# Four cross-attention layers, two in flight: other places for layer 1's phases among the later layers'

## Chip, cores and metric

The kernel runs on one core of a Trainium2 chip. The metric is the device time of one execution in microseconds (us), taken as the median of several runs. Five engines work side by side and meet at semaphores: TensorE (PE, matrix products and transposes into PSUM), VectorE (DVE), ScalarE (ACT, activation functions), GpSimd (POOL) and SyncE (SP, which issues transfers here).

## The reference

A batch of 8 sequences (128 positions by 256 channels) goes through four blocks in float32:

```
x = L0(x, ctx)   # non-local block, 1x1 convolutions, batch norm: a product of small matrices
x = L1(x, ctx)   # 16 heads of width 8 over 256 columns, then mean and variance
                 # of the attended values rescale the instance-normed x
x = L2(x, ctx)   # layer norm, self-attention (16 heads), cross-attention (16 heads), MLP of 1024 with gelu
x = L3(x, ctx)   # RWKV block: five mixes, a scan over time with decay, group norm, gate, channel mix
```

Layer 1's attention is taken in two passes: scores whose row maxima are kept, and later the scores shifted by these maxima, their exponentials and the product with the values (and squared values).

## The kernel before, in words

The batch is cut into four pairs of samples. **Stage A** is layers 0 and 1 of one pair, **stage B** layers 2 and 3 of the pair before. `trips` writes three pieces for every engine: a walk of stage A alone for pair 0, a loop of three trips in which A of pair i and B of pair i-1 run together, and a last walk of B alone. A's tiles and PSUM banks (PA) are others than B's (PB), so the two only share the engines.

Each stage is a list of phases, PHASES_A and PHASES_B. An engine's code for a stage is a generator that yields a phase's name and then emits that phase's instructions. `order` puts the two lists together, and `walk` follows that one list for PE, DVE, ACT, POOL and SP. So every engine has a fixed order of instructions; an engine that waits in one phase can't go on to the next.

A's phases: "pg", "mt", "k", "bt", "y", "q" (layer 0 and the projections of layer 1; "k" and "q" end in splits into three bf16 parts on DVE and in transfers to and from DRAM that stack them into KS and QS); then 32 score phases ("s", b, h), called s below, each two matmuls of 256 columns on PE (L1054) and one maximum on DVE (L690), with three PSUM banks between them, so that PE can be at most three ahead; ("max", b), which turns the maxima and sends them through DRAM into QS; "norm" and "unit" (the instance norm of x); then 32 shifted phases ("t", b, h), called t, each two matmuls (L1079), one exponential on ACT (L509), with two banks between them, and after every fourth a group of 8 products with the values (L1093) and one copy by DVE (L729); ("o", b, q) turns the result; "var" and "x2" make the input of layer 2. PE and ACT wait at the end of "x2" until DVE has written X2.

B's phases: layer norm ("ln", i) and ("hat", i); "q" and "kv"; four attention units u (0 and 1 self, 2 and 3 cross), each with scores in two halves, exponentials, "norm", three "turn" phases (transposes, L1205), "ctx" (products with the values, L1214) and "tail"; the feed-forward ("ff", 0) to ("ff", 3) (L1228) and "ff2" (L1150); then layer 3: "xi", "tx", five "mix", "td1", "v3", "td2", "k3", "r3", "ruk", four "spread" (products with a selector, L1286, spread v over the state; the scans L921 on DVE read them), "g3", "sum" (L1297), "bonus" (O3, L932), "centre", "gvar", "og", "wo", ("ln", 4), ("hat", 4), "xk", "fr", "fv" (L964).

The order before comes from a table of five rows, each of which spreads a run of A's phases evenly over a run of B's:

```
after.setdefault(first + i * (last - first) // len(group), []).append(phase)
```

Of the kernel before, what the change touches and what calls it, by code (L numbers as in the profile page):

```python
# [66 lines left out]
def four_layers(nc, x, ctxt, kv_mask, self_mask, cross_mask, cols, rows, wa, ww_t, theta_w, wh, wo, w_ff1, w_ff2,  # L67
                w3, maa_w1, maa_w2, td_w1, td_w2, sel, gather, out):
    with ExitStack() as stack:
# [255 lines left out]
        AMONG = (("pg", "q", ("ln", 0), ("kv", 0)),
                 ("q", ("s", 0, 0), ("ctx", 0, 0), ("ctx", 0, 1)),
                 (("s", 0, 0), "norm", ("turn", 1, 0), ("ff", 3)),
                 ("norm", ("t", 0, 0), ("ff", 3), "ff2"),
                 (("t", 0, 0), None, "ff2", "fv"))
# [1061 lines left out]
```

How the kernel before makes its waits and increments, by code:

```python
        def link(eng, name, it, ins):  # L276
            chain_at[name] = chain_at.get(name, 0) + 1
            ins.then_inc(chain_sem[name], 1)
            eng.wait_ge(chain_sem[name], it * CHAIN[name] + chain_at[name])
# [78 lines left out]
        def sp_stage_a(sp, it):  # L359
            at = it * PAIR if isinstance(it, int) else sp.snap(it * PAIR)
            yield "pg"
            if not isinstance(it, int):
                sp.wait_ge(x2_ready, due(x2_ready, it, 0))
            sp.dma_start(CTX[:, :, :], ctxt[bass.ds(at, PAIR)].rearrange("b c n -> c b n")).then_inc(ctx_in, 16)
            sp.dma_start(X0[:, :, :], x[bass.ds(at, PAIR)].rearrange("b c n -> c b n")).then_inc(x0_in, 16)
            sp.dma_start(MASK8[:, :, :], kv_mask[bass.ds(at, PAIR)].partition_broadcast(P)).then_inc(mask_in, 16)
            yield "k"
            sp.wait_ge(mbias_ready, due(mbias_ready, it, 1))
            sp.dma_start(mask_dram, MBIAS[0:H1, :]).then_inc(mask_out, 16)
            sp.wait_ge(kp_ready, due(kp_ready, it, 1))
            for slot in range(K_SLOTS):
                sp.dma_start(k_dram[slot].rearrange("d h n -> h d n"), QKP[:, 1, slot % NSPLIT, :]).then_inc(k_out, 16)
            sp.wait_ge(mask_out, due(mask_out, it, 16))
            if isinstance(it, int):
                sp.wait_ge(ones_ready, 2)
            sp.dma_start(KS[ROW_MASK:ROW_MASK + 1, :, :], mask_dram.rearrange("(o h) n -> o h n", o=1)).then_inc(stack_in, 16)
```

## Time and profile before

| what | value |
|---|---|
| time, median of 3 runs | 1046.53 us (1043.53 to 1048.48) |
| the profiled execution's own time | 1048.29 us |
| its span, first to last instruction | 1046.5 us |
| PE busy | 684.6 us (65%) |
| DVE busy | 635.3 us (61%) |
| ACT busy | 352.8 us (34%) |
| POOL busy | 89.4 us (9%) |
| mean granted TensorE clock | 0.786 |
| chain that ended last | PE 55%, DVE 31%, issue 7%, ACT 4%, DMA 2% |

The span has five pieces: A alone to 119 us, three trips, and B alone from about 847 us. No engine is full over the whole; what bounds the kernel changes from phase to phase.

### The profile page before, as it was taken

To read this page: it belongs to the slowest core of one execution; us is meant where nothing else is said; L and a number is where in the kernel's file an instruction comes from. 1 tells how busy PE (TensorE), PEld (TensorE's weight loads), DVE (VectorE), ACT (ScalarE), POOL (GpSimd) and SP (SyncE) were. 2 spreads that over 40 slices of the span, in tenths; PEclk is the share of its full clock that TensorE was granted. 3 is DMA by queue.
4 is the path that set the end of the run, shared out by engine and by line. 5 is a ranking of instruction groups with operands and counts; after the bars stand their busy time and mean duration, and the time that the engine had idled before them with its cause. 6 is when DMAs were issued, how large, how long until landed. Compare 5 with 4: busy or idle time off the path is not lost.

```text
span 1046.5 us, 11490 instructions
## 1 busy us (share of the span) xinstructions
PE 684.6 (65%) x3880; PEld 478.7 (46%) x3880; DVE 635.3 (61%) x1249; ACT 352.8 (34%) x930; POOL 89.4 (9%) x84
## 2 busy tenths in 40 slices
PE   5358565657976566468886564757897554557854
PEld 3013454446464354346454453535565344445533
DVE  3471577885375477796356458796437557662373
ACT  2024343334333243433433134333532234433111
POOL 4000010000201010000101001010011001000200
PEclk9998787668698677868798776867889676778886
DMA  3750032000000132000000032000000000000000
GB/s 95 203 202 1 24 72 61 2 1 3 1 1 7 35 72 61 1 3 3 1 1 6 23 80 65 1 3 1 3 1 6 0 11 1 1 0 1 1 0 10
DMA packets 13579, 27.69 MB, mean 26 GB/s; under 512 B 2540, under 2 KB 11788, under 8 KB 12428
## 3 DMA queue, kind: packets, MB, share of 16 engines
q1 hardware_dynamic: 9168, 16.78, 6.7%
q10 hardware_dynamic: 3648, 9.55, 2.5%
q0 software_dynamic: 704, 0.59, 0.3%
q8 instruction: 35, 0.57, 0.2%
q14 instruction: 24, 0.20, 0.1%
HBM read 21.41 MB, written 5.51 MB: 26 GB/s over the span
## 4 chain that ended last, share of the span: by engine, by line
PE 55%; DVE 31%; issue 7%; ACT 4%; DMA 2%; SPq 0%; POOL 0%; ACTq 0%; DVEq 0%
PE PB L1136 6%; PE PB L1150 6%; PE PB L1205 5%; DVE AREA_B L840 4%; DVE MX L831 4%; PE PB L1228 3%; PE PA L1093 3%; PE PB L1214 3%; DVE AREA_B L825 3%; PE PB L1196 3%; PE PA L1079 3%; PE PB L1297 3%; DVE MX L690 2%; PE PA L1054 2%; DVE AREA_B L852 2%
## 5 line engine op out<-in xcount | busy, mean ns | idle before, releaser
L565 ACT ACTIVATE AREA_B<-AREA_B,NMX 128x128 f32<-128x128 f32 x256 | 99.0, 388 | 105.9 <-DVE NMX L832 105.7
L1205 PE MATMUL PB<-ident,AREA_B 128*128 128x128 f32 x256 | 61.2, 417 | 110.0 <-DVE AREA_B L852 110.0
L690 DVE TENSOR_REDUCE MX<-PA 128x2 f32<-128x512 f32 x128 | 83.9, 684 | 43.5 <-PE PA L1054 42.8
L1205 PEld LDWEIGHTS PB<-ident,AREA_B 128*128 128x128 f32 x256 | 51.9, 224 | 116.4 <-DVE AREA_B L852 115.3
L509 ACT ACTIVATE AREA_A<-PA 128x512 f32<-128x512 f32 x128 | 71.2, 594 | 88.8 <-PE PA L1079 87.8
L1054 PE MATMUL PA<-KS,QS 73*128 73x256 bf16 x256 | 63.5, 358 | 41.3 <-DMA QS<-q_parts 18.1
L1079 PE MATMUL PA<-QS,KS 76*128 76x256 bf16 x256 | 52.6, 325 | 12.1 <-ACT AREA_A L509 9.7
L1054 PEld LDWEIGHTS PA<-KS,QS 73*128 73x128 bf16 x256 | 24.5, 117 | 69.5 <-DVE MX L690 35.0
L1196 PE MATMUL PB<-AREA_B 32*128 32x128 f32 x512 | 43.8, 326 | 18.1 <-DVE X L786 17.0
L729 DVE COPY OT<-PA 128x256 f32<-128x256 f32 x32 | 13.5, 421 | 66.6 <-PE PA L1093 66.5
L1136 PE MATMUL PB<-XI,W 128*128 128x256 f32 x64 | 28.8, 628 | 37.4 <-DVE AREA_B L915 24.4
L1196 PEld LDWEIGHTS PB<-AREA_B 32*128 32x128 f32 x512 | 37.8, 224 | 26.0 <-DVE X L786 19.0
L565 ACT ACTIVATION_READ_ACCUMULATOR AREA_B<-AREA_B,NMX 128x1 f32 x256 | 47.7, 186 | 0.0
L1129 PE MATMUL PB<-ident,SX 128*128 128x128 f32 x80 | 18.3, 370 | 43.3 <-DVE SX L771 43.3
L831 DVE TENSOR_REDUCE MX<-AREA_B 128x4 f32<-128x512 f32 x64 | 43.7, 682 | 1.1
L1079 PEld LDWEIGHTS PA<-QS,KS 76*128 76x128 bf16 x256 | 22.6, 106 | 46.7 <-ACT AREA_A L509 24.4
L852 DVE TENSOR_TENSOR AREA_B<-AREA_B,RR 128x512 f32<-128x512 f32 (+1 forms) x48 | 41.7, 870 | 1.6
L1093 PE MATMUL PA<-AREA_A,VV 128*32 128x256 f32 x512 | 42.3, 462 | 0.0
L1136 PEld LDWEIGHTS PB<-XI,W 128*128 128x128 f32 x64 | 19.9, 326 | 45.2 <-DVE AREA_B L915 26.3
L921 DVE TENSOR_TENSOR_SCAN AREA_B<-WS,AREA_B 128x256 f32<-128x256 f32 x64 | 38.9, 671 | 0.3
L1228 PE MATMUL PB<-LNT,W 128*128 128x256 f32 x128 | 37.5, 454 | 1.9 <-DVE LNT L776 1.9
L437 POOL TENSOR_TENSOR AREA_B<-AREA_B,LNT 128x512 f32<-128x512 f32 x16 | 20.1, 1264 | 211.7 <-DVE AREA_B L891 211.3
(223 smaller groups left out, 1398.0 us busy)
## 6 DMA issues: line engine op xcount, KB each, us to landing
KS<-k_parts SPq DMA_DIRECT2D x12, 384.0 KB
QS<-q_parts SPq DMA_DIRECT2D x12, 384.0 KB
k_parts<-AREA_A SPq DMA_DIRECT2D x20, 128.0 KB, 2.4
W<-in_w_ff_dram ACTq DMA_DIRECT2D x2, 1024.0 KB, 12.2
W<-in_w_dram ACTq DMA_DIRECT2D x1, 2048.0 KB, 16.7
q_parts<-AREA_A SPq DMA_DIRECT2D x12, 128.0 KB, 2.4
WH<-in_wh_dram ACTq DMA_DIRECT2D x1, 1536.0 KB, 6.6
CTX<-in_ctxt_dram SPq DMA_DIRECT2D x4, 256.0 KB, 2.8
```

The source lines that it names most:

```text
L509: nc.scalar.activation(PT[:, u % (2 * G), :, :], PA[:, u % 2, :], ACT.Exp).then_inc(t_exp, 1)
L565: last = nc.scalar.activation(SM[:, h, :], SM[:, h, :], ACT.Exp, bias=NMX2[:, h:h + 1], accum_out=RS2[:, h:h + 1])
L690: v.tensor_reduce(MX[:, b, :, h], PA[:, u % 3, :].rearrange("p (q k) -> p q k", q=2), AX.X, ALU.max).then_inc(s_max, 1)
L831: step(v.tensor_reduce(MX2[:, hs], SM[:, hs, :], AX.X, ALU.max))
L1054: last = mm(PA[:, u % 3, q * N:(q + 1) * N], QS[0:K_SCORES, h, o:o + 128], KS[0:K_SCORES, h, b * N:(b + 1) * N], start=True, stop=True)
L1079: last = mm(PA[:, u % 2, k * N:(k + 1) * N], KS[0:K_SHIFTED, h, o:o + 128], QS[0:K_SHIFTED, h, b * N:(b + 1) * N], start=True, stop=True)
L1093: last = mm(PA[32 * g:32 * g + 32, 2 + t % 2, 0:N], VV[:, 2 * b + k, VC * hh:VC * hh + 32], PT[:, (b * H1 + hh) % (2 * G), k, :], start=(k ...
L1136: last = mm(PB[:, bank, e * T:(e + 1) * T], w(c, e), src(c), start=(c == 0), stop=(c == 1))
L1150: last = mm(PB[:, bank, b * N:(b + 1) * N], src(c, b), w(c), start=(c == 0), stop=(c == n - 1))
L1196: last = mm(PB[:, g, t * C:(t + 1) * C], QT[32 * g:32 * g + 32, t, b * C:(b + 1) * C], KT[32 * g:32 * g + 32, t // 2, b * C:(b + 1) * C], ...
L1205: last = tr(PB[:, h // 4, (h % 4) * C:(h % 4 + 1) * C], SM[:, h, :], ident[:, :])
L1228: last = mm(PB[:, o // 2, (o % 2) * T:(o % 2 + 1) * T], W1[:, c, o * P:(o + 1) * P], LNT[:, c, :], start=(c == 0), stop=(c == 1))
```

## The change

Only the table AMONG and the function `order` that reads it change. Each row of the new table is a count and a phase of B: so many of A's next phases stand behind that phase, on all engines alike. No instruction is added, removed or changed, and the order within A and within B stays.

```
-        AMONG = (("pg", "q", ("ln", 0), ("kv", 0)),
...
+        AMONG = ((2, ('ln', 0)), (1, ('hat', 0)), (1, ('norm', 0)), (1, ('turn', 0, 2)), (1, ('score', 1, 0)),
...
         def order():
...
-            after = {}
-            for a0, a1, b0, b1 in AMONG:
-                group = PHASES_A[PHASES_A.index(a0):PHASES_A.index(a1) if a1 else None]
-                first, last = PHASES_B.index(b0), PHASES_B.index(b1)
-                for i, phase in enumerate(group):
-                    after.setdefault(first + i * (last - first) // len(group), []).append(phase)
-            return [x for i, phase in enumerate(PHASES_B) for x in [("B", phase)] + [("A", p) for p in after.get(i, [])]]
+            left, after = list(PHASES_A), {}
+            for n, phase in AMONG:
+                after[phase] = [left.pop(0) for _ in range(n)]
+            assert not left and set(after) <= set(PHASES_B) | {None}
+            return [("A", p) for p in after.get(None, [])] + [
+                x for phase in PHASES_B for x in [("B", phase)] + [("A", p) for p in after.get(phase, [])]]
```

Where A's phases stand behind B's in a trip, before and now:

| A's phases | before | now |
|---|---|---|
| bt, y, q | hat 0, q 0, ctx 0 0 | norm 0, turn 0 2, score 1 0 |
| s 0 0 to s 0 15 | turn 1 0 to turn 2 1, about one per phase | three at hat 1 and q 1, four in unit 2, seven in unit 3, two at ln 2 |
| max 0, s 1 0 to s 1 15, max 1, norm | turn 2 2 to ff 1, norm at ff 3 | 2 s at hat 2, then 3, 2, 5 and 4 behind ff 0 to ff 3, with max 1 and norm |
| unit; t 0 0 to t 0 19 | unit at ff 3, t from ff2 to td2 | unit and 2 t at ln 3, 5 t at hat 3, the rest from tx to td2 |
| o 0 0, o 0 1 | k3, r3 | k3, r3 |
| t 1 0 to t 1 19 | ruk to ln 4, one or two per phase (t 1 0 at r3) | 2 at ruk, 1 at spread 0 1, 7 at spread 1 0, 6 at spread 1 1, 2 at g3, 2 at bonus |
| o 1 0, o 1 1, var, x2 | hat 4 (both o), xk, fr | centre, gvar, og, ln 4 |

**TensorE at the transposes of attention unit 1** before (L1205 the transposes of "turn", L1054 a phase s, L1214 the first "ctx"; the lines of the changed file stand two higher from here on):

```order
66 L1205 MATMUL PB<-ident,AREA_B 128x128 x8
67 L1049 ISA
68 L1054 MATMUL PA<-KS,QS 128x256 x2
69 L1203 REGISTER_ALU
70 L1205 MATMUL PB<-ident,AREA_B 128x128 x4
71 L1054 MATMUL PA<-KS,QS 128x256 x2
72 L1203 REGISTER_ALU
73 L1205 MATMUL PB<-ident,AREA_B 128x128 x4
74 L1054 MATMUL PA<-KS,QS 128x256 x2
75 L1209 REGISTER_ALU
76 L1214 MATMUL PB<-AREA_B,V 32x128 x8
```

The same place now:

```order
66 L1207 MATMUL PB<-ident,AREA_B 128x128 x8
67 L1205 REGISTER_ALU
68 L1207 MATMUL PB<-ident,AREA_B 128x128 x4
69 L1205 REGISTER_ALU
70 L1207 MATMUL PB<-ident,AREA_B 128x128 x4
71 L1211 REGISTER_ALU
72 L1216 MATMUL PB<-AREA_B,V 32x128 x8
```

The score phases are gone from unit 1; the maxima that answer to them are gone from DVE's list at the same place.

**TensorE in the feed-forward** before (L1228 is "ff", L1062 the transposes of ("max", 1)):

```order
174 L1228 MATMUL PB<-LNT,W 128x256 x4
175 L1051 REGISTER_ALU
176 L1054 MATMUL PA<-KS,QS 128x256 x2
177 L1228 MATMUL PB<-LNT,W 128x256 x4
178 L1058 REGISTER_ALU
179 L1060 ISA
180 L1062 MATMUL PA<-ident,MX 16x128 x2
181 L1228 MATMUL PB<-LNT,W 128x256 x8
182 L1150 MATMUL PB<-W,AREA_B 128x256 x16
```

And now, from ff 0 to ff 1 (the two gaps behind hold five and four more pairs):

```order
147 L1230 MATMUL PB<-LNT,W 128x256 x4
148 L1056 MATMUL PA<-KS,QS 128x256 x2
149 L1053 REGISTER_ALU
150 L1056 MATMUL PA<-KS,QS 128x256 x2
151 L1053 REGISTER_ALU
152 L1056 MATMUL PA<-KS,QS 128x256 x2
153 L1230 MATMUL PB<-LNT,W 128x256 x4
```

One score phase stood between ff 0 and "ff2" before; 14 stand there now.

**TensorE at layer 3's spread and gate** before (L1286 is "spread", L1136 "g3", L1297 "sum", L1079 a phase t, L1093 its products with the values):

```order
221 L1286 MATMUL PB<-V,SEL 128x256 x4
222 L1079 MATMUL PA<-QS,KS 128x256 x2
223 L1286 MATMUL PB<-V,SEL 128x256 x4
224 L1079 MATMUL PA<-QS,KS 128x256 x4
225 L1286 MATMUL PB<-V,SEL 128x256 x4
226 L1079 MATMUL PA<-QS,KS 128x256 x2
227 L1087 REGISTER_ALU
228 L1089 REGISTER_ALU
229 L1093 MATMUL PA<-AREA_A,VV 32x256 x8
230 L1136 MATMUL PB<-XI,W 128x256 x4
```

And now:

```order
219 L1288 MATMUL PB<-V,SEL 128x256 x4
220 L1081 MATMUL PA<-QS,KS 128x256 x10
221 L1089 REGISTER_ALU
222 L1091 REGISTER_ALU
223 L1095 MATMUL PA<-AREA_A,VV 32x256 x8
224 L1081 MATMUL PA<-QS,KS 128x256 x4
225 L1288 MATMUL PB<-V,SEL 128x256 x4
226 L1081 MATMUL PA<-QS,KS 128x256 x4
227 L1095 MATMUL PA<-AREA_A,VV 32x256 x8
228 L1081 MATMUL PA<-QS,KS 128x256 x6
```

Seven phases t stand ahead of the last spread and six, with two groups of products, between it and "g3"; before, two and one of them stood there.

## Rows read from the trace of the kernel before

**Rows 1.** Busy time by windows (start:end, length, then engines): trip 2, last walk.

```profile
core 0: us, PE busy (x) PEld busy (x) DVE busy (x) ACT busy (x) POOL busy (x), PEclk, DMA share, GB/s
362.55:605.08 242.53, 165.51 (x971) 118.83 (x971) 158.32 (x315) 88.45 (x233) 20.47 (x19) 0.77 0.08 20
847.50:1046.50 199.00, 118.98 (x638) 92.51 (x636) 109.16 (x203) 59.33 (x184) 16.27 (x13) 0.75 0.01 2
```

**Rows 2.** The same view: six stretches of trip 2.

```profile
362.55:405.29 42.74, 28.74 (x190) 22.63 (x190) 29.67 (x61) 17.88 (x62) 4.93 (x4) 0.74 0.28 63
405.29:481.03 75.74, 43.98 (x316) 33.05 (x316) 63.80 (x121) 26.53 (x101) 6.32 (x5) 0.73 0.06 12
481.03:499.74 18.71, 17.41 (x73) 14.06 (x72) 9.29 (x23) 7.90 (x13) 0.00 (x0) 0.86 0.01 3
499.74:536.85 37.11, 32.99 (x173) 18.45 (x171) 12.96 (x36) 16.29 (x29) 6.32 (x5) 0.77 0.00 1
536.85:563.30 26.45, 20.81 (x110) 16.91 (x109) 21.13 (x32) 5.62 (x11) 2.90 (x5) 0.94 0.03 6
563.30:605.08 41.78, 21.58 (x117) 13.73 (x115) 21.48 (x47) 14.23 (x20) 0.00 (x0) 0.76 0.08 21
```

**Rows 3.** The same view: stretches of the last walk.

```profile
880.90:942.75 61.85, 31.89 (x252) 26.74 (x252) 43.96 (x86) 26.44 (x101) 6.33 (x5) 0.71 0.00 1
942.75:960.41 17.66, 16.00 (x64) 13.13 (x64) 0.54 (x2) 6.41 (x11) 0.00 (x0) 0.90 0.00 1
```

**Rows 4.** Timeline of TensorE at the start of trip 2 (start us, us).

```profile
371.26 0.70 PE L1022 MATMUL PA<-AT,THW 64*128 64x256 f32 x2 [0.51 <-DVE AT L667]
...
373.22 1.89 PE L1143 MATMUL PB<-LNT,WH 128*128 128x256 f32 x8
...
374.94 1.03 PE L1035 MATMUL PA<-X,BT 128*128 128x256 f32 x4
```

**Rows 5.** Timeline of VectorE, attention units 0 and 1, trip 2.

```profile
397.03 0.43 DVE L652 CAST AREA_A<-AREA_A 128x512 bf16<-128x512 f32 x1 [2.08 <-ACT AREA_A L483]
...
405.29 1.29 DVE L825 SCALAR_TENSOR_TENSOR AREA_B<-PB,SMASK 128x512 f32<-128x512 f32 x2 [1.38 <-PE PB L1196]
```

**Rows 6.** Groups by line, VectorE, trip 2.

```profile
L690 DVE TENSOR_REDUCE MX<-PA 128x2 f32<-128x512 f32 x32 | 21.5, 686 | 9.2 <-PE PA L1054 8.9
```

**Rows 7.** Groups by line, TensorE, trip 2.

```profile
L1054 PE MATMUL PA<-KS,QS 73*128 73x256 bf16 x64 | 14.9, 338 | 7.8 <-DVE X L786 3.4 <-DVE MX L690 3.1 <-issue 1.2
```

**Rows 8.** Timeline of TensorE, feed-forward of trip 2.

```profile
481.72 3.75 PE L1228 MATMUL PB<-LNT,W 128*128 128x256 f32 x8 [0.38 <-DVE LNT L776]
...
492.46 7.17 PE L1150 MATMUL PB<-W,AREA_B 128*128 128x256 f32 x32 [0.93 <-ACT AREA_B L578]
```

**Rows 9.** Timeline of ScalarE, around phase ln 3 of trip 2.

```profile
501.00 1.28 ACT L519 ACT_TABLE_LOAD   x1
502.60 1.28 ACT L509 ACT_TABLE_LOAD   x1
```

**Rows 10.** Timeline of ScalarE, layer 1 alone, first walk.

```profile
74.89 1.08 ACT L509 ACTIVATE AREA_A<-PA 128x512 f32<-128x512 f32 x2 [0.21 <-PE PA L1079]
76.19 1.08 ACT L509 ACTIVATE AREA_A<-PA 128x512 f32<-128x512 f32 x2 [0.21 <-PE PA L1079]
```

**Rows 11.** Timeline of TensorE, layer 3's spread and gate, trip 2.

```profile
540.75 1.89 PE L1286 MATMUL PB<-V,SEL 128*128 128x256 f32 x8
...
551.67 3.38 PE L1136 MATMUL PB<-XI,W 128*128 128x256 f32 x8 [5.64 <-DVE AREA_B L915]
```

**Rows 12.** Timeline of VectorE, from the bonus to the output, trip 2.

```profile
563.30 0.69 DVE L932 TENSOR_TENSOR O<-PB,V 128x512 f32<-128x512 f32 x1 [3.41 <-PE PB L1297]
...
599.56 0.69 DVE L964 SCALAR_TENSOR_TENSOR R<-R,PB 128x512 f32<-128x512 f32 x1 [2.19 <-PE PB L1150]
```

**Rows 13.** The same view, same work, last walk.

```profile
1013.16 0.69 DVE L932 TENSOR_TENSOR O<-PB,V 128x512 f32<-128x512 f32 x1 [3.56 <-PE PB L1297]
...
1042.49 0.69 DVE L964 SCALAR_TENSOR_TENSOR R<-R,PB 128x512 f32<-128x512 f32 x1 [7.81 <-PE PB L1150]
```

More of the change, by code:

```diff
@@ L322, in four_layers @@
         assert len(set(PHASES_A)) == len(PHASES_A) and len(set(PHASES_B)) == len(PHASES_B)
-        AMONG = (("pg", "q", ("ln", 0), ("kv", 0)),
[L326 to L329, printed above, removed]
-        def order():
-            after = {}
-            for a0, a1, b0, b1 in AMONG:
-                group = PHASES_A[PHASES_A.index(a0):PHASES_A.index(a1) if a1 else None]
-                first, last = PHASES_B.index(b0), PHASES_B.index(b1)
-                for i, phase in enumerate(group):
-                    after.setdefault(first + i * (last - first) // len(group), []).append(phase)
-            return [x for i, phase in enumerate(PHASES_B) for x in [("B", phase)] + [("A", p) for p in after.get(i, [])]]
+        AMONG = ((2, ('ln', 0)), (1, ('hat', 0)), (1, ('norm', 0)), (1, ('turn', 0, 2)), (1, ('score', 1, 0)),
+                 (2, ('hat', 1)), (1, ('q', 1)), (1, ('norm', 2)), (2, ('turn', 2, 2)), (1, ('ctx', 2, 1)),
+                 (1, ('exp', 3, 0)), (1, ('exp', 3, 1)), (2, ('turn', 3, 2)), (1, ('ctx', 3, 0)), (2, ('ctx', 3, 1)),
+                 (2, ('ln', 2)), (3, ('hat', 2)), (3, ('ff', 0)), (2, ('ff', 1)), (5, ('ff', 2)), (6, ('ff', 3)),
+                 (3, ('ln', 3)), (5, ('hat', 3)), (3, 'tx'), (1, ('mix', 0)), (3, ('mix', 1)), (2, ('mix', 2)),
+                 (1, ('mix', 3)), (2, ('mix', 4)), (1, 'td2'), (1, 'k3'), (1, 'r3'), (2, 'ruk'), (1, ('spread', 0, 1)),
+                 (7, ('spread', 1, 0)), (6, ('spread', 1, 1)), (2, 'g3'), (2, 'bonus'), (1, 'centre'), (1, 'gvar'),
+                 (1, 'og'), (1, ('ln', 4)))
+        def order():
+            left, after = list(PHASES_A), {}
[4 more added lines that the diff above has]
+                x for phase in PHASES_B for x in [("B", phase)] + [("A", p) for p in after.get(phase, [])]]
         def walk(**stages):
```

## The prediction

> **What bounds the kernel now.** First the windows by trip: each of the three trips takes about 242.5 us, of which TensorE is busy 165.5 and VectorE 158.3, and stage B alone, with everything else gone, takes 199.0 in the last walk [rows 1]. So no engine is full and a trip is only 43 us longer than B alone: the trip is B's chain, stretched wherever an instruction of A stands in front of one of B on the engine that B is waiting for. The first walk (A alone) and the last (B alone) keep their order and can't change; all of the answer is three times what one trip changes. Then the same view by stretches of trip 2 [rows 2], and beside them the same work of B alone [rows 3]. In the attention stretch VectorE is the bound (63.8 busy of 75.7) and TensorE waits; in the feed-forward it is the other way round (TensorE 17.4 of 18.7, VectorE 9.3); in the mixes TensorE is the bound again (33.0 of 37.1); in the scans VectorE (21.1 of 26.5); from the bonus to the output neither is (21.6 and 21.5 of 41.8), there B is a chain of small steps. The change moves A's maxima from where VectorE is the bound to where it idles. The shifted phases stay in the mixes, and the last of them move from the output's chain into the scans.
>
> **Start of the trip.** "bt" and "y" leave the front of TensorE's list. The row of L1022 waits 0.51 and from it to B's L1143 pass 1.96 us, "y" takes about 0.9 of its 1.03 [rows 4]; B's projections start that much earlier: -3.4. Moved behind norm 0, "bt" runs while TensorE waits for VectorE. VectorE's split of q (four instructions, 2.2 us, beginning at 397.03) stood in front of unit 1's first scores and behind a wait of 2.08; now it stands behind them, and the addition of y (0.75, the reduction of equally many columns takes 0.69 [rows 6]) falls into that wait. The scores begin about 0.9 earlier and the second half 2.2 - 0.9 = 1.3 later, since the wait of 1.38 in front of it is for TensorE and remains [rows 5]. Sum: -2.1.
>
> **Attention, 405.29 to 481.03.** 75.7 us against 61.9 alone, so 13.9 us go to the 30 score phases in it (0.46 each) [rows 2, 3]. They are paid where the maximum (0.69 us, [rows 6]) stands on the busy VectorE; a pair of matmuls costs TensorE 14.9/32 = 0.47 [rows 7]. 16 phases remain, and most stand behind "turn" or "ctx", where VectorE waits anyhow and TensorE's share is what counts. I go through them: three around hat 1 fill waits for LNT and for the queries, 0.4; in unit 2 one maximum in front of a copy (0.2) and three pairs between "turn" and the next scores, 1.3; two maxima in front of norm 3, 0.95; five pairs from turn 3 2 on, one of them in the wait for the context's copy, 1.7; two maxima in front of the layer norm's reciprocal, 0.9. That is 5.4 of the 13.9: -8.4. Bounds: each of the 16 still costs 0.46, -6.5; half of my 5.4, -11.
>
> **Feed-forward.** One score phase stood there, 14 do now, and here TensorE pays: 13 x 0.45 = 5.9. The last burst is four phases, then ("max", 1) needs the last maximum: VectorE at 0.67 us each (21.5/32) ends about 1.25 behind TensorE; this takes the place of the wait of 0.93 for ScalarE in front of ff2 [rows 6, 8]. Two phases and the turned maxima of ("max", 0) ahead of ff 0 add 0.3. Sum: +6.5. VectorE's load rises by 14 x 0.67 = 9.4 and about 2 for ("max", 0), to some 21 of 25 us: "norm" ends under ff2's 7.17 [rows 8]. If VectorE set the pace it would be 14 x 0.67 = +9.4; if pairs ran in the gaps, +5.3.
>
> **ln 3 to the last mix.** "unit" (1.7 us of VectorE, three instructions on 512 columns at 0.69 less overlap) now stands between the statistics and the reciprocal, but ScalarE need not go from square root to exponential and back there (two loads of 1.28 [rows 9]): even. Five t at hat 3 come at the exponentials' pace of 0.65 (pairs start 1.30 apart [rows 10]) and hold "tx" up by 0.3; bunches in the mixes 0.2. +0.5.
>
> **Scans.** Two t fewer between "spread" 0 0 and 0 1: -0.4. The seven t behind the third spread take 7 x 0.65 + 1.07 = 5.6 us on TensorE from about 542.9, the last spread 1.89 (a warm one is the row at 540.75), and six t with two groups of products 6.0: "g3" begins near 556.3, not at 551.67 [rows 11]. Then it is not preceded by an idle stretch and should take 1.9, not 3.38. The sum ends 2 later by this, between 1.3 (t's at 0.55) and 2.6. +1.6 together.
>
> **Bonus to output.** 36.3 us from O's product to the output's product, 29.3 for the same alone [rows 12, 13]. After the change the o phases fill waits at "centre" and "gvar" (0.65 of them not hidden), "var" lies under "wo" on TensorE, and "x2" puts three VectorE instructions of 0.7 (2.1 us) between the statistics and the reciprocal of the last layer norm. 29.3 + 0.65 + 2.1 = 32.1: -4.2.
>
> **The sum.** -2.1 - 8.4 + 6.5 + 0.5 + 1.6 - 4.2 = -6.1 us a trip, -18.3 in three. The profiled execution has a span of 1046.5 and a time of 1048.29; the median of the runs is 1046.53, 1.8 below its time. 1048.3 - 18.3 = 1030.0 for a like execution, 1046.5 - 18.3 = **1028.2** for a like median.
>
> **A rule on ScalarE.** The row shows a load of 1.28 at 501.00 and the next ScalarE load at 502.60, with the square root between them, so a switch costs 1.3 here [rows 9]. The Trainium skill, "ScalarE: Activation LUTs", section "What ACT_TABLE_LOAD costs", puts a switch at 1.28 and a drain of 1.38, 2.66 together; by it, two switches fewer in ln 3 would give up to 2.8 us a trip more, 8 in all. The trace disagrees, and I go by the row.
>
> **The rivals.**
> *More than that (0.2).* The maxima left in attention cost half of what I count and the t phases in the scans cost nothing: -2.1 - 11 + 5.5 + 0.5 - 0.4 - 4.2 = -11.7 a trip, 1011. For it: TensorE is idle over half of attention. Against: each pair behind "turn" is ahead of the next scores in the queue.
> *The second half fills up (0.2).* VectorE sets the pace in the feed-forward (+9.4) and attention keeps the average price (-6.5), with the scans at +2.6: -2.1 - 6.5 + 9.4 + 0.5 + 2.2 - 4.2 = -0.7 a trip, 1044; half-way cases lie at 1036 and above.
> *Slower: TensorE at its lower clock in the scans and sum (0.06).* The granted clock is 0.94 in that stretch now, between 0.77 and 0.76 around it [rows 2], and the first gate product took 3.38 us at 1.2 GHz where eight like matmuls take 1.89 at 2.4 [rows 11]. If the packed queue ran at 1.2 GHz, the 16 spread matmuls and the t groups would end 4 later, g3 would keep its 3.38 (1.5), and the sum would double, 7 more: +12.5 on -6.1, 1066. It decides from +6.1 on. Against: the stretch becomes denser in matmuls, and what precedes the slow row is an idle wait of 5.64.
> The Trainium skill, "TensorE: Matmul & The Clock Gate", section "What's actually happening", has idleness as what lowers the clock; by it the emptied attention would be the place that loses, not the scans. There the trace has 0.71 for B alone against 0.73 [rows 2, 3], and that 0.71 is already in the 61.9 that I count from.
> *Nothing (0.04).* The stretches trade with each other within 5 us.
>
> **How the numbers follow.** Forecast 0.5, its own range 1019 to 1036. What a measurement tells from no change is about 0.5%, 5 us: within 1041.3 to 1051.8 lie "nothing" and a quarter of the second half's case. Faster 0.86, same 0.08, slower 0.06. The range that leaves out half of the highest gains, a part of the filled half and the slow case is 1011 to 1041.
>
> **What would show it.** In the changed profile: units 1 to 3 free of L692 between transposes and the attention stretch near 67 us; "ff 0" to ff2's end near 25 with VectorE over three quarters busy; "g3" with no idle wait for VectorE before it and 1.9 us long; O's product to the output near 32. It would be wrong if the first score phase waited for q's transfers at hat 1 (20 us after the split), if "g3" came more than 5 us later, or if the granted clock of a stretch fell by 0.1.

## The result and the profile after

The changed kernel takes 983.26 us (median of 4 runs, 981.52 to 987.63); the kernel before, run beside it, 1045.03 us (1042.23 to 1048.48, 4 runs). The ratio is 0.9414, with a 95% interval of 0.9369 to 0.9459. The forecast was 1028.2 with a range of 1011 to 1041: the direction was right, the size was not. 61.8 us were gained where 18.3 were forecast.

From the page of the kernel after: the span, the busy times, and the granted TensorE clock in 40 slices.

```profile
span 980.4 us, 11475 instructions
PE 640.6 (65%) x3880; PEld 457.3 (47%) x3880; DVE 633.7 (65%) x1249; ACT 337.3 (34%) x918; POOL 89.0 (9%) x84
PEclk9555677778899776778899777868899767778886
```

TensorE is busy for 44 us less than before (684.6) in 980.4 us instead of 1046.5, though its matmuls are the same. VectorE's busy time has hardly moved (635.3 before). That alone says that a part of the gain is matmuls that ran faster, or beside each other. 36.2 of the 44.0 us lie in the three trips, 7.8 in the first and last walk. The granted clock says it only by trip: 0.78, 0.77 and 0.77 before, 0.81, 0.81 and 0.82 after. Its mean over the span does not show it (0.786 before, 0.780 after), because the first walk, with the same order in both, has 0.92 before and 0.63 after.

Windows of the kernel after: trip 2 and the last walk, as in [rows 1].

```profile
340.61:562.59 221.98, 153.90 (x971) 113.88 (x971) 157.70 (x312) 83.33 (x230) 20.34 (x19) 0.81 0.09 21
784.40:980.40 196.00, 116.35 (x638) 90.15 (x636) 109.11 (x203) 59.33 (x184) 16.25 (x13) 0.76 0.01 2
```

The three trips together last from 119.0 to 784.4, 665.4 us; before, from 120.8 to 847.5, 726.7. So 61.3 of the 66.1 us of span are in the trips; 1.8 and 3.0 lie in the first and last walk, whose order did not change. They can't be laid to the table, which leaves these walks alone: over all the kernels below the first trip starts anywhere from 116.5 to 123.6 us.

The six stretches of trip 2 after, cut at the same instructions as [rows 2].

```profile
340.61:379.91 39.30, 27.84 (x190) 22.22 (x190) 29.11 (x57) 18.13 (x64) 4.82 (x4) 0.76 0.23 56
379.91:446.02 66.11, 37.06 (x286) 29.83 (x287) 53.69 (x102) 26.02 (x99) 6.32 (x5) 0.71 0.09 21
446.02:469.21 23.19, 20.81 (x102) 16.41 (x101) 18.04 (x38) 6.62 (x12) 0.00 (x0) 0.90 0.02 5
469.21:501.22 32.01, 27.07 (x173) 15.77 (x172) 14.33 (x39) 14.91 (x28) 6.30 (x5) 0.89 0.00 1
501.22:526.38 25.16, 23.74 (x156) 17.34 (x158) 21.79 (x33) 8.98 (x17) 2.36 (x4) 1.00 0.03 7
526.38:562.59 36.21, 17.39 (x73) 12.31 (x72) 20.74 (x46) 8.66 (x13) 0.54 (x1) 0.78 0.09 25
```

| stretch of trip 2 | before | after | difference | forecast |
|---|---|---|---|---|
| start | 42.7 | 39.3 | -3.4 | -2.1 |
| attention | 75.7 | 66.1 | -9.6 | -8.4 |
| feed-forward | 18.7 | 23.2 | +4.5 | +6.5 |
| ln 3 to the last mix ("mixes") | 37.1 | 32.0 | -5.1 | +0.5 |
| scans | 26.5 | 25.2 | -1.3 | +1.6 |
| bonus to the next trip ("tail") | 41.8 | 36.2 | -5.6 | -4.2 |
| trip | 242.5 | 222.0 | -20.5 | -6.1 |

Every stretch came out better than its forecast, and the mixes by most. There both kernels issue 173 matmuls, as many of each kind, in another order, and TensorE is busy 27.07 us instead of 32.99. From the addition of the feed-forward's result (the start of the stretch) to the first matmul of "tx" the change takes 7.92 us where the kernel before takes 7.41; from there to the end of the stretch 24.1 where it takes 29.7. So all of the gain lies behind the start of tx, where TensorE is busy throughout in both kernels. The windows below cut this part where the granted clock changes, first before, then after.

```profile
507.15:512.10 4.95, 4.95 (x28) 2.44 (x28) 0.00 (x0) 1.39 (x4) 0.00 (x0) 0.70 0.02 3
512.15:516.50 4.35, 4.35 (x24) 2.52 (x20) 2.39 (x6) 1.84 (x4) 2.12 (x2) 1.00 0.00 0
516.50:527.50 11.00, 11.00 (x53) 4.85 (x52) 2.84 (x7) 3.26 (x6) 4.21 (x4) 0.53 0.00 0
527.53:536.00 8.47, 8.47 (x57) 6.49 (x54) 2.29 (x6) 2.36 (x5) 0.00 (x0) 1.00 0.01 2
```

```profile
477.13:482.90 5.77, 5.77 (x31) 2.42 (x30) 0.37 (x1) 1.77 (x6) 0.00 (x0) 0.62 0.01 3
482.93:490.90 7.97, 7.97 (x65) 4.37 (x65) 3.50 (x9) 4.42 (x8) 3.81 (x3) 1.00 0.00 0
490.90:500.30 9.40, 9.40 (x58) 6.89 (x57) 3.52 (x9) 2.66 (x6) 2.50 (x2) 1.00 0.00 0
```

Before, the clock had risen to 2.4 GHz and then fell for 11 us to 1.2 GHz with TensorE busy in all 11.00 of them. After, it rises once behind the start of tx and stays up. Rows of the timeline of TensorE show the same matmuls at either level, before and after (L1248 there is L1250 here, L1254 is L1256, L1259 is L1261):

```profile
517.98 2.07 PE L1248 MATMUL PB<-TX,MW 32*128 32x256 f32 x4
...
520.95 2.07 PE L1254 MATMUL PB<-TXB,MW2B 32*128 32x256 f32 x4
...
523.49 1.97 PE L1259 MATMUL PB<-AREA_B,TW 128*64 128x256 f32 x4
```

```profile
482.93 1.13 PE L1250 MATMUL PB<-TX,MW 32*128 32x256 f32 x4
...
489.83 0.48 PE L1250 MATMUL PB<-TX,MW 32*128 32x256 f32 x1
489.85 0.48 PE L1256 MATMUL PB<-TXB,MW2B 32*128 32x256 f32 x1
...
490.90 1.08 PE L1261 MATMUL PB<-AREA_B,TW 128*64 128x256 f32 x4
```

The rows at 489.83 and 489.85 show a second, smaller cause. The four matmuls of the fourth mix and the four of the fifth, each on 32 rows of the array, run side by side: the eight take 1.07 us (to 490.90), as long as four alone at this clock. In the new order no matmul of A stands between these two mixes; before, two pairs of t phases did (519.98), and they ran one after the other.

### The profile page after: what moved, and what is told of

It is laid out like the page before. It is cut to its first block, busy times and chain, and to the rows that moved or that the text cites. A ratio compares the mean times of both kernels' runs of the same rounds, so it can differ in the third digit from the quotient of the medians.

```text
span 980.4 us, 11475 instructions
## 1 busy us (share of the span) xinstructions
PE 640.6 (65%) x3880; PEld 457.3 (47%) x3880; DVE 633.7 (65%) x1249; ACT 337.3 (34%) x918; POOL 89.0 (9%) x84
## 4 chain that ended last, share of the span: by engine, by line
PE 54%; DVE 32%; issue 7%; ACT 3%; DMA 2%; SPq 0%; ACTq 0%; POOL 0%; DVEq 0%
PE PB L1152 7%; PE PB L1207 6%; PE PB L1138 6%; DVE AREA_B L842 4%; DVE MX L833 4%; PE PB L1230 4%; PE PA L1095 3%; PE PB L1198 3%; DVE MX L692 3%; PE PA L1081 3%; PE PB L1216 3%; DVE AREA_B L827 3%; PE PB L1299 3%; PE PB L1288 3%; DVE AREA_B L854 2%
## 5 line engine op out<-in xcount | busy, mean ns | idle before, releaser
L1207 PE MATMUL PB<-ident,AREA_B 128*128 128x128 f32 x256 | 58.6, 423 | 113.5 <-DVE AREA_B L854 113.5
L692 DVE TENSOR_REDUCE MX<-PA 128x2 f32<-128x512 f32 x128 | 80.6, 681 | 37.9 <-PE PA L1056 37.9
L1056 PE MATMUL PA<-KS,QS 73*128 73x256 bf16 x256 | 54.1, 336 | 29.2 <-DMA QS<-q_parts 21.7
L1198 PE MATMUL PB<-AREA_B 32*128 32x128 f32 x512 | 38.9, 310 | 24.3 <-DVE X L788 23.2
L1056 PEld LDWEIGHTS PA<-KS,QS 73*128 73x128 bf16 x256 | 24.3, 113 | 55.2 <-issue 24.6
L434 POOL TENSOR_TENSOR AREA_B<-AREA_B,SFILL 128x512 f32<-128x512 f32 x16 | 20.2, 1262 | 322.7 <-DVE AREA_B L827 322.7
L1198 PEld LDWEIGHTS PB<-AREA_B 32*128 32x128 f32 x512 | 33.7, 210 | 31.5 <-DVE X L788 26.4
L1131 PE MATMUL PB<-ident,SX 128*128 128x128 f32 x80 | 15.7, 330 | 45.6 <-DVE SX L773 45.6
L833 DVE TENSOR_REDUCE MX<-AREA_B 128x4 f32<-128x512 f32 x64 | 43.7, 682 | 1.1
L1081 PEld LDWEIGHTS PA<-QS,KS 76*128 76x128 bf16 x256 | 20.2, 103 | 49.7 <-ACT AREA_A L511 38.3
L1095 PE MATMUL PA<-AREA_A,VV 128*32 128x256 f32 x512 | 39.1, 432 | 0.0
L1138 PE MATMUL PB<-XI,W 128*128 128x256 f32 x64 | 24.4, 548 | 20.4 <-DVE O L959 12.9
```

The source lines that it names most:

```text
L692: v.tensor_reduce(MX[:, b, :, h], PA[:, u % 3, :].rearrange("p (q k) -> p q k", q=2), AX.X, ALU.max).then_inc(s_max, 1)
L833: step(v.tensor_reduce(MX2[:, hs], SM[:, hs, :], AX.X, ALU.max))
L1056: last = mm(PA[:, u % 3, q * N:(q + 1) * N], QS[0:K_SCORES, h, o:o + 128], KS[0:K_SCORES, h, b * N:(b + 1) * N], start=True, stop=True)
L1081: last = mm(PA[:, u % 2, k * N:(k + 1) * N], KS[0:K_SHIFTED, h, o:o + 128], QS[0:K_SHIFTED, h, b * N:(b + 1) * N], start=True, stop=True)
L1095: last = mm(PA[32 * g:32 * g + 32, 2 + t % 2, 0:N], VV[:, 2 * b + k, VC * hh:VC * hh + 32], PT[:, (b * H1 + hh) % (2 * G), k, :], start=(k ...
L1138: last = mm(PB[:, bank, e * T:(e + 1) * T], w(c, e), src(c), start=(c == 0), stop=(c == 1))
```

## Experiments

Every kernel here writes its places as a table in the new form, so that groups of phases can be moved one by one. **Front** is bt, y and q; **scores** is all s, both max and norm; **shifted** is unit, all t, all o, var and x2. A group stands at either its old or its new places. Results first, then the readings. "Stretches" are those of trip 2 in us, in the order start, attention, feed-forward, mixes, scans, tail. Each ratio is to runs of the kernel before beside that kernel; their medians lie between 1045.0 and 1047.3 us.

| kernel | median us | ratio, 95% interval | stretches | clock in mixes, scans |
|---|---|---|---|---|
| before | 1045.03 | | 42.7 75.7 18.7 37.1 26.5 41.8 | 0.77, 0.94 |
| front_only | 1054.29 | 1.0104, 1.0069 to 1.0139 | 39.1 82.6 18.8 37.1 26.5 41.3 | 0.77, 0.94 |
| scores_only | 1027.22 | 0.9834, 0.9793 to 0.9875 | 43.2 66.3 24.5 32.1 27.5 41.2 | 0.89, 0.88 |
| shifted_only | 1035.02 | 0.9895, 0.9857 to 0.9934 | 42.4 76.9 18.7 39.4 25.2 36.8 | 0.70, 1.00 |
| front_scores | 1017.81 | 0.9744, 0.9690 to 0.9799 | 43.5 66.4 24.6 32.2 27.5 41.4 | 0.89, 0.88 |
| front_shifted | 1044.15 | 0.9986, 0.9961 to 1.0010 | 40.1 83.0 18.5 39.3 25.2 36.9 | 0.70, 1.00 |
| scores_shifted | 995.04 | 0.9504, 0.9455 to 0.9553 | 42.8 66.2 23.2 32.0 25.2 36.0 | 0.89, 1.00 |
| the change (all three) | 983.26 | 0.9414, 0.9369 to 0.9459 | 39.3 66.1 23.2 32.0 25.2 36.2 | 0.89, 1.00 |
| before_mixes | 995.96 | 0.9540, 0.9489 to 0.9591 | 43.4 66.4 24.6 32.2 25.2 37.7 | 0.89, 1.00 |
| front_q_late | 1059.46 | 1.0129, 1.0072 to 1.0186 | 39.9 77.8 18.0 39.8 28.1 41.8 | 0.70, 0.88 |
| before_dense | 1054.32 | 1.0111, 1.0046 to 1.0176 | 43.3 76.0 18.8 34.5 27.7 42.2 | 0.90, 0.88 |
| before_later | 1053.23 | 1.0054, 1.0015 to 1.0093 | 46.9 76.3 20.5 32.9 27.7 41.6 | 0.90, 0.88 |
| split_x2 | 986.65 | 0.9419, 0.9365 to 0.9472 | 43.2 66.4 23.3 32.1 25.2 35.4 | 0.89, 1.00 |

**One group at a time.** The theory was that the gains of the groups are those of their stretches.

front_only:

```
-        AMONG = ((2, ('ln', 0)), (2, ('hat', 0)), (1, ('q', 0)), (1, ('ctx', 0, 0)), (1, ('turn', 1, 0)),
+        AMONG = ((2, ('ln', 0)), (1, ('hat', 0)), (1, ('norm', 0)), (1, ('turn', 0, 2)), (1, ('score', 1, 0)),
+                 (1, ('turn', 1, 0)),
...
```

> Only bt, y and q stand at their new places; the rest of layer 1 stays where it was. Additive theory (each stretch's gain belongs to what was moved in it): the stretch from the trip's start to unit 1's second scores falls from 42.7 to about 39.3 us, the others stay, 3 x 3.4 = 10 us, about 1035. Rival (the gains depend on each other): no gain or a loss here, since bt and q now come in front of scores that are still followed by maxima, 1040 or more.

scores_only:

```
+        AMONG = ((2, ('ln', 0)), (2, ('hat', 0)), (1, ('q', 0)), (1, ('ctx', 0, 0)), (2, ('hat', 1)),
+                 (1, ('q', 1)), (1, ('norm', 2)), (2, ('turn', 2, 2)), (1, ('ctx', 2, 1)), (1, ('exp', 3, 0)),
...
+                 (7, ('ff', 3)), (2, 'ff2'), (1, ('ln', 3)), (2, ('hat', 3)), (1, 'xi'), (2, 'tx'),
...
```

> Only the score phases, both max phases and norm are at their new places. Additive theory: attention 75.7 to about 66, feed-forward 18.7 to about 23.2, the mixes keep their 37.1 us and their granted clock of 0.77: -5.1 a trip, about 1030. Rival (the denser feed-forward ahead of the mixes is what keeps TensorE's clock up in them): the mixes fall to about 32 at a clock near 0.9 here already, -10 a trip, about 1015.

shifted_only:

```
+                 (1, ('hat', 2)), (1, ('ff', 0)), (1, ('ff', 1)), (1, ('ff', 3)), (3, ('ln', 3)),
+                 (5, ('hat', 3)), (3, 'tx'), (1, ('mix', 0)), (3, ('mix', 1)), (2, ('mix', 2)),
...
+                 (7, ('spread', 1, 0)), (6, ('spread', 1, 1)), (2, 'g3'), (2, 'bonus'), (1, 'centre'), ...
```

> Only unit, the shifted phases, o, var and x2 are at their new places. Additive theory: mixes 37.1 to 32 with the granted clock at about 0.9 (TensorE at 2.4 GHz between the first and the last mix, where the kernel before has 11 us at 1.2 GHz), scans 26.5 to 25.2, output chain and loop turn 41.8 to 36.2: -12 a trip, about 1010. Rival (clock set by the feed-forward ahead): mixes stay at 37, -7 a trip, about 1025.

The ratios of the three are 1.0% above, 1.7% below and 1.1% below the kernel before: 1.7% of gain together, against 5.9% for the change. The parts are not additive. No kernel of the three came out as its additive theory had it: front_only has the shorter start (39.1) and loses in attention, as the rival said (1040 or more); scores_only has the stretches of the rival in the mixes (32.1 at 0.89), but at 1027 is nearer to the additive 1030 than to 1015; shifted_only has its scans and nearly its tail, and mixes of 39.4 where the theory had 32 and the rival 37. Two stretches say where to look. First, the front group alone makes attention 6.9 us longer. Windows of its attention stretch and the timeline of TensorE there:

```profile
402.27:484.90 82.63, 49.46 (x316) 36.20 (x316) 64.07 (x121) 26.11 (x99) 6.32 (x5) 0.67 0.07 17
```

```profile
408.01 1.97 PE L1214 MATMUL PB<-ident,AREA_B 128*128 128x128 f32 x8 [5.79 <-DVE AREA_B L861]
412.57 0.61 PE L1063 MATMUL PA<-KS,QS 73*128 73x256 bf16 x2 [2.59 <-DMA QS<-q_parts]
```

The first score phase still stands at turn 1 0 and now waits 2.59 us for q's transfer, in front of B's transposes. The busy time of TensorE in the same 316 matmuls also grew, from 43.98 to 49.46, at a clock of 0.67 (before 0.73).

Second, scores_only and shifted_only change the mixes in opposite directions:

```profile
489.07:521.20 32.13, 28.19 (x169) 16.24 (x170) 12.95 (x35) 15.72 (x29) 6.34 (x5) 0.89 0.00 1
```

```profile
495.27:534.71 39.44, 34.91 (x173) 19.00 (x172) 14.34 (x40) 14.92 (x28) 6.29 (x5) 0.70 0.00 0
```

The first, scores_only, has the mixes' own order of before and takes as long as the change, 32.1. The sum is another one, though. From the start of tx on it takes 25.7 us, 4.0 less than before with the same matmuls in the same order: that is the clock. The other 1.0 lies ahead of tx and only moved: its feed-forward ends 1.4 later, and ScalarE is further on when the stretch begins. The second has the mixes' order of the change and loses 2.3 us. With this same order from ln 3 on, the changed kernel takes 32.0.

**The pairs.** scores_shifted, front_scores and front_shifted combine the rows shown above.

> Everything at its new place but bt, y and q. Additive theory, from what the three groups did alone (front +2.5, scores -8.3, shifted -3.6 us a trip): -11.9 a trip, about 1010. Interaction theory (the front group alone loses because the first score phase then waits for q's transfers, and the clock of the mixes depends on the feed-forward, not on what is moved in them): attention 66, feed-forward 23, mixes 32, scans 25, output 36, -17 a trip, about 994.

> bt, y, q and the score phases with max and norm at their new places, the rest as before. Additive theory: +2.5 - 8.3 = -5.8 a trip, about 1029. Interaction theory: the first score phase at hat 1 no longer waits for q's transfers, so the front group's 3.6 us are kept: -12 a trip, about 1010.

> The front group (bt, y, q) and the shifted phases (unit, t, o, var, x2) at their new places, the score phases at their old ones: the last of the pairs of groups. Theory (front and scores need each other, shifted and scores need each other, front and shifted don't): the front's loss of 1.0% and the shifted group's gain of 1.05% add up, 1045 us with a before of 1045, attention near 82 us in trip 2 with a wait for q's transfers ahead of the first scores, mixes near 39. Rival (the groups gain whenever any two stand together): below 1030.

scores_shifted came out as the interaction theory said (994 forecast, 995.0 measured), and front_shifted as the theory that front and shifted don't need each other (1045, 1044.2). front_scores came out between its two theories, at 1017.8. It has the attention stretch of scores_only (66.4), so the front's loss there is gone. The front's gain is not kept, though: its starts take 38.8, 43.5 and 43.4 us in the three trips. By ratios, front and scores together are 1.9% better than their sum, scores and shifted 2.3% better, front and shifted 0.1% better (0.9986 where 1.0104 and 0.9895 add to 0.9999); these three account for the change within 0.2%. In front_shifted the wait for q is there again:

```profile
410.41 0.61 PE L1061 MATMUL PA<-KS,QS 73*128 73x256 bf16 x2 [3.62 <-DMA QS<-q_parts]
```

By place, in trip 2: front with scores gains in attention, 66.4 where the parts add to 73.2, 6.8 us, and gives 3.9 back in the start, 43.5 where they add to 39.6. Scores with shifted: mixes 32.0 where the parts add to 34.4, feed-forward 23.2 for 24.5, scans 25.2 for 26.2, attention 66.2 for 67.5, 6.0 us in all.

**front_q_late: is it the wait?** As front_only, but the first nine scores all stand at hat 1.

```
-                 (1, ('turn', 1, 0)), (1, ('turn', 1, 1)), (1, ('turn', 1, 2)), (1, ('ctx', 1, 0)),
-                 (1, ('ctx', 1, 1)), (1, ('tail', 1)), (1, ('ln', 1)), (1, ('kv', 1)), (1, ('hat', 1)),
+                 (9, ('hat', 1)),
```

> As front_only (bt, y, q at their new places), but the first eight score phases, which stood in unit 1 and at ln 1 and kv 1, all stand at hat 1 with the ninth; all other phases at their old places. Theory (front alone loses because the first scores wait for q's transfers): the wait of 2.59 us is gone and so is what the low clock cost behind it; attention 75 to 78 us instead of 82.6, time 1030 to 1040. Rival (the front's loss is the lower clock or the emptier start, whatever the scores do): attention near 82 again, time near 1054.

Timeline of TensorE at hat 1, and windows of attention and mixes:

```profile
424.61 0.82 PE L1061 MATMUL PA<-KS,QS 73*128 73x256 bf16 x6
426.43 0.39 PE L1061 MATMUL PA<-KS,QS 73*128 73x256 bf16 x2 [0.99 <-DVE MX L697]
```

```profile
407.93:485.72 77.79, 48.56 (x316) 35.54 (x316) 63.52 (x121) 26.12 (x99) 6.32 (x5) 0.65 0.08 18
...
503.73:543.58 39.85, 35.73 (x174) 19.27 (x171) 12.95 (x36) 16.31 (x29) 6.32 (x5) 0.70 0.00 0
```

The wait is gone and attention is 77.8, within the 75 to 78 expected. That is 4.8 less than in front_only with the clock no higher (0.65). It fits the wait and what it held up as the larger part of the 6.9, but doesn't show it: eight score phases and their maxima also left unit 1 and the phases behind it, and this run does not part the two. The mixes and scans, in which nothing was moved, are now at 0.70 and 0.88 and take 4.3 us more than in the kernel before. The kernel is no faster than front_only, and the forecast of 1030 to 1040 was wrong. The feed-forward has the higher clock here (0.90, 18.0 us) and the mixes behind it the lower one, so a warm feed-forward is not enough to keep the clock up in them.

**before_mixes: place or clock?** The change, with norm, unit and the first image's t phases back at their old places from ff 3 to r3.

```
-                 (2, ('ln', 2)), (3, ('hat', 2)), (3, ('ff', 0)), (2, ('ff', 1)), (5, ('ff', 2)), (6, ('ff', 3)),
-                 (3, ('ln', 3)), (5, ('hat', 3)), (3, 'tx'), (1, ('mix', 0)), (3, ('mix', 1)), (2, ('mix', 2)),
+                 (7, ('ff', 3)), (2, 'ff2'), (1, ('ln', 3)), (2, ('hat', 3)), (1, 'xi'), (2, 'tx'),
+                 (1, ('mix', 0)), (2, ('mix', 1)), (1, ('mix', 2)), (2, ('mix', 3)), (1, ('mix', 4)), ...
```

> The new table with unit, norm and the t phases of the first image back at their old places, from ff 3 to r3; all else new. Theory (the clock in the mixes is set by what runs ahead of them, not by what stands in them): the mixes stay near 32 us at a granted clock of 0.89 and the time is within 4 us of the new kernel's 983. Rival (the new places of the t phases at hat 3 and tx give the 5 us): mixes near 37 us at about 0.77, time near 998.

```profile
342.50:385.87 43.37, 31.90 (x190) 24.66 (x190) 29.43 (x59) 18.18 (x64) 4.82 (x4) 0.70 0.21 50
...
452.27:476.86 24.59, 21.32 (x104) 16.59 (x102) 19.64 (x42) 8.32 (x14) 0.00 (x0) 0.90 0.02 5
476.86:509.02 32.16, 28.21 (x169) 16.23 (x170) 12.94 (x35) 15.73 (x29) 6.33 (x5) 0.89 0.00 1
```

The mixes keep 32.2 us at 0.89 with their old phases in them, which rules out the rival that the new places there give the 5 us. They give a part: from the start of tx on it takes 25.7 us as scores_only does, and the change 24.1; 1.1 of these 1.6 us are the fourth and fifth mix side by side. The time was not within 4 us of the change but 12.7 above it. The feed-forward takes 24.6, 1.4 more than with the new places: its last phase now carries unit's three instructions on VectorE (L720 to L724, to 476.83), in front of the residual at 476.86, when TensorE has long ended ff2 (475.5). The start of trip 2 took 43.4 at 0.70, that of the change 39.3 at 0.76, with the same instructions. The tail took 37.7 for 36.2.

**before_dense and before_later: can the mixes' clock be had otherwise?** Both keep the places of before. before_dense puts one more matmul, whose result is overwritten, in front of each of the first four mixes' products:

```
+                mm(PB[:, f, 0:T], W3[:, 0, 0, 0:P], LNT[:, 0, :], start=True, stop=True)
                 for e in range(2):
                     last = mm(PB[:, f, e * T:(e + 1) * T], MW2[...
```

> The kernel before, with one more matmul (128 rows by 128 columns of weights, 256 columns moved, its result overwritten) in front of each of the first four mixes; it adds work only. Theory that the 11 us at 1.2 GHz in the mixes come from how little of the array the matmuls there use: the clock stays up, the mixes lose 5 us and gain 1.7, -3.4 a trip, about 1036. Rival (the clock falls there whatever the matmuls are): +1.7 a trip or more, 1051 to 1056.

before_later computes the last quarter of the feed-forward's first product twice:

```
+                if o >= 6:
+                    for c in range(2):
+                        last = mm(PB[:, o // 2, (o % 2) * T:(o % 2 + 1) * T], W1[:, c, o * P:(o + 1) * P], LNT[:, c, :],
+                                  start=(c == 0), stop=(c == 1))
                 last.then_inc(ff_mm, 1)
```

> The kernel before, with the last quarter of the feed-forward's first product computed twice (four more dense matmuls a trip, about 1.8 us in the feed-forward, same result). It only adds work. Theory that the second stretch at 1.2 GHz in the mixes depends on when TensorE's work falls and not on what it is: the feed-forward takes 1.8 more and the mixes 3 to 5 less, 1037 to 1043. Rival (that stretch belongs to the mixes' own matmuls between the shifted phases): +1.8 a trip and in the last walk, about 1053.

Windows of the mixes, before_dense and then before_later:

```profile
502.52:537.06 34.54, 30.41 (x181) 17.94 (x179) 12.96 (x36) 16.22 (x29) 6.32 (x5) 0.90 0.00 1
```

```profile
508.60:541.51 32.91, 28.52 (x173) 16.29 (x171) 12.95 (x35) 16.14 (x29) 6.34 (x5) 0.90 0.00 0
```

Both stretches become shorter, by 2.6 and 4.2 us, though each kernel has only more work to do, and in both the scans get 1.2 longer at a clock of 0.88. As whole kernels both are slower, as the rivals had it (1051 to 1056, 1053), though the mixes did what the theories said: before_later pays 1.8 in the feed-forward and 4.2 in the start of trip 2 (46.9 at 0.68), and before_dense's trips are as long as those of before (241.9 and 242.5 us for the first two); it loses in the two walks, 4.4 us of it in the mixes of the last, where its added matmuls only cost time. So the clock of the mixes is not tied to the moved phases, and before_later, which leaves the mixes' own matmuls alone, shows that it is not tied to these alone either; but pushing it up in one stretch is no gain in itself.

**split_x2: a better version?** In the change, x2 puts three VectorE instructions between the statistics and the reciprocal of the last layer norm. This kernel moves them behind "xk"; TensorE's transposes, as a phase of their own called "turned", stay at ln 4, and its wait for X2 moves to its next use of those banks.

```
-        PHASES_A += ["var", "x2"]
+        PHASES_A += ["var", "turned", "x2"]
...
-            yield "x2"
+            yield "turned"
             pe.wait_ge(std_ready, ...
...
-            pe.wait_ge(x2_ready, due(x2_ready, it, 1))
```

> The changed kernel, with TensorE's transposes of x2 in a phase of their own behind ln 4 and the rest of x2 behind xk, and TensorE's wait for X2 moved to its next use of those banks. If x2's three VectorE instructions are what stands between the last layer norm's statistics and its reciprocal (2.1 us a trip in the open), output chain and loop turn fall from 36.2 to 34.1 and the whole is about 977. Rival: the later loads for the next trip or the three instructions in front of the gate show up instead, 983 or more.

VectorE of the change, then of split_x2, from the statistics to the next product's input:

```profile
542.43 0.15 DVE L767 BATCH_NORM_AGGREGATE BMV<-BST 128x2 f32<-128x6 f32 x1
542.52 0.69 DVE L748 TENSOR_TENSOR X<-X,PA 128x512 f32<-128x512 f32 x1
...
544.69 0.17 DVE L771 RECIPROCAL RSD<-SDV 128x2 f32<-128x2 f32 x1
```

```profile
549.80 0.15 DVE L767 BATCH_NORM_AGGREGATE BMV<-BST 128x2 f32<-128x6 f32 x1
550.32 0.17 DVE L771 RECIPROCAL RSD<-SDV 128x2 f32<-128x2 f32 x1 [0.36 <-ACT SDV L521]
```

The reciprocal comes 1.7 earlier, as meant, so the price of x2 there was 1.7. Only 0.7 of it arrives at the output (29.85 us from O's product instead of 30.53): the eight matmuls of "fr" take 2.78 where the change has 1.89, at the lower clock, and ScalarE's load of 1.28 for the last function (L623) starts behind a wait of 1.36 for them, where the change has none. 986.65 against 983.26 is no gain; the intervals of the two ratios overlap nearly wholly. The start of trip 2 also took 43.2, where the change has 39.3. The forecast of 977 was wrong.

## Why the prediction was wrong, step by step

**What failed.** The step "ln 3 to the last mix: +0.5" measured -5.1, the largest miss: 5.6 of the 14.4 us by which the trip was off. What this step added up came true: from the stretch's start to tx, with one table load instead of two around the square root, unit in the chain and five t at hat 3, it takes 0.5 more (7.92 for 7.41). What failed is what it put at nothing: it priced everything behind tx with the clock of before. There the stretch took 24.1 for 29.7. 4.0 of these 5.6 us are the clock, as scores_only and before_mixes show, which have 25.7 there with the matmuls and the order of before; the spell of 11.00 us at 1.2 GHz is gone in them without a single phase in the mixes at a new place. 1.1 are the fourth and fifth mix side by side, which the forecast did not see. The remaining 0.5 is near one pair of a t phase that now stands ahead of tx; no run parts it. With the new places of the mixes alone the clock gets worse, not better (shifted_only, 39.4). The forecast had a rival on the clock only for the worse, and for the scans.

This step alone does not carry the miss. With -5.1 in its place the sum is -11.7 a trip, 1011, and the kernel took 983. The other 8.8 us of the trip lie in the five other terms, which all erred to the same side: 1.3, 1.2, 2.0, 2.9 and 1.4.

**Start, -2.1, measured -3.4.** In the three trips of the change it is -2.4, -3.4 and -3.0. Over all trips of all kernels the stretch took 37.3 us (at 0.82) to 43.7 (at 0.70) with the front group at its new places and 40.6 (at 0.79) to 46.9 (at 0.68) without. The order gave a gain, but its size hangs on the clock, and the miss of 1.3 is less than that spread. That the change has the shorter start in all three trips is not explained by its order: front_scores, before_mixes and split_x2 have the same order there and took 43.5, 43.4 and 43.2 in trip 2.

**Attention, -8.4, measured -9.6.** Right in kind. VectorE, the bound, is busy 53.69 instead of 63.80 [rows 2], 10.1 less, and the stretch gave 9.6; 14 maxima at 0.69 make 9.7. The 16 phases that remain were priced one by one at 5.4 and cost 4.3 (66.1 over the 61.85 of [rows 3]).

**Feed-forward, +6.5, measured +4.5.** TensorE sets the pace, as said: the addition of the feed-forward's result waits 0.67 for the end of ff2. The mis-sized term is the price of a pair, 13 x 0.45 = 5.9. The 14 pairs between ff 0 and ff2 take 4.8 us and the one before took 0.4, +4.4: five pairs behind ff 0 and ff 1 take 1.27 together, the nine behind ff 2 and ff 3, where they wait for maxima, 3.55. The 0.47 of [rows 7] is a mean over a trip with both levels of the clock. The matmuls of "ff" themselves took 8.6 us instead of 9.2, at a clock of 0.90 instead of 0.86. VectorE was busy 18.0 of 23.2, just over three quarters, as said, where the sum had 21 of 25. In scores_only and before_mixes, with unit at its old place, the stretch is 1.4 longer: not by TensorE, but because unit then stands in front of that addition, as it did before the change in a wait of 3.46. The wait of TensorE for the last maximum is here, before the turned maxima, near the forecast (1.25):

```profile
461.88 0.38 PE L1064 MATMUL PA<-ident,MX 128*16 128x128 f32 x2 [1.48 <-DVE MX L692]
462.10 7.07 PE L1152 MATMUL PB<-W,AREA_B 128*128 128x256 f32 x32
```

**Scans, +1.6, measured -1.3.** The timeline of TensorE at the last two spreads and the gate, after:

```profile
504.69 1.89 PE L1288 MATMUL PB<-V,SEL 128*128 128x256 f32 x8
506.42 0.60 PE L1081 MATMUL PA<-QS,KS 76*128 76x256 bf16 x4
507.49 0.88 PE L1081 MATMUL PA<-QS,KS 76*128 76x256 bf16 x4 [0.47 <-ACT AREA_A L511]
508.57 0.39 PE L1081 MATMUL PA<-QS,KS 76*128 76x256 bf16 x2 [0.20 <-ACT AREA_A L511]
508.89 1.07 PE L1095 MATMUL PA<-AREA_A,VV 128*32 128x256 f32 x16
509.90 0.61 PE L1081 MATMUL PA<-QS,KS 76*128 76x256 bf16 x4
510.34 1.89 PE L1288 MATMUL PB<-V,SEL 128*128 128x256 f32 x8
512.07 0.60 PE L1081 MATMUL PA<-QS,KS 76*128 76x256 bf16 x4
...
516.58 1.99 PE L1138 MATMUL PB<-XI,W 128*128 128x256 f32 x8
```

The gate product follows without a wait and takes 1.99, as forecast, and begins 15.4 us into the stretch; it began at 14.8 before, and 19.4 was forecast. The t groups are shorter: seven take 3.9 us (506.42 to 510.34) where 5.6 were forecast, six with two groups of products 4.5 where 6.0 were. The formula "7 x 0.65 + 1.07" adds two things that lie beside each other: while TensorE does the products, ScalarE evaluates the exponentials that the next pairs wait for, and the first two pairs find both banks free. That is 3.2 too much, and 1.6 - 3.2 = -1.6 is near the measured -1.3. shifted_only has the same 25.2 us.

**Tail, -4.2, measured -5.6.** From O's product (526.38) to the output's (556.91) it takes 30.5, where 32.1 was forecast and 36.3 stood before [rows 12]:

```profile
526.38 0.69 DVE L934 TENSOR_TENSOR O<-PB,V 128x512 f32<-128x512 f32 x1 [1.90 <-PE PB L1299]
...
556.91 0.69 DVE L966 SCALAR_TENSOR_TENSOR R<-R,PB 128x512 f32<-128x512 f32 x1 [7.34 <-PE PB L1152]
```

The same work alone takes 29.3, in the last walk of the change too, so 1.2 came on top where 2.75 was forecast. Up to the addition behind "wo" the o phases cost 0.3, not 0.65; x2 was priced at 2.1 and costs 1.7 (split_x2). From the reciprocal to the output the trip is 0.8 faster than the same work alone (12.2 for 13.0): there the matmuls of "fr" take 1.89 where they take 2.29 alone, and the transposes 0.63 where they take 1.12. This too is a clock that the forecast took over from a row.

**The rivals.** "More than that" had the right side, with -11.7 a trip against -20.5: its attention term of -11 was too large and its other terms missed the mixes. "The second half fills up" did not happen: over the feed-forward as a whole TensorE stayed the bound. "Lower clock in the scans" went the other way, 1.00 instead of 0.94 [rows 2]. The wait for q's transfer, which the forecast named as what would make it wrong, is real where the scores stay in unit 1 (front_only, front_shifted), and the change, which starts them at hat 1, does not have it. The sign "if the granted clock of a stretch fell by 0.1" was looked for on the wrong side: the clock of the mixes rose by 0.12.

**The table loads.** Before, ScalarE loads a table three times between unit and the t phases of hat 3: at 494.60, and at 501.00 and 502.60 around the square root [rows 9]. In the change one load is left, at 471.32 behind the square root; in before_mixes all three are back. From the stretch's start to the reciprocal of the layer norm it takes 2.88 us before, 3.43 in the change and 2.31 in before_mixes, so unit's three instructions in that chain cost more than the missing loads give back, and no run here has the one without the other. The Trainium skill, "ScalarE: Activation LUTs", "What ACT_TABLE_LOAD costs", has a drain of 1.38 beside the load, from which the forecast made an estimate of up to 8 us in all. No drain shows in the rows before: the square root begins at 502.29, 0.01 behind the end of the load, and the next load 0.02 behind the square root.

**What stays open.** Why the clock falls for 11 us in the mixes of before and not in those of the change was not found. What was shown is that it isn't set by the places of A's phases in the mixes alone, and that added matmuls at two different places ahead or within remove it too. Nor is it settled which part of the scores' move does it, the thinner attention or the fuller feed-forward, nor why the start of trip 2 is short in the change and long in three kernels with the same order there.
